# A graph network's edge rows: one column in sixteen looked up by ScalarE instead of gathered by GpSimd

### What does this kernel compute?

```python
def egnn_conv(x, src, dst, edge_attr, W_msg, W_edge, W_root, b):        # layers 1 and 2
    msg = x[src] @ W_msg + edge_attr @ W_edge
    agg = segment_max(msg, dst, num_segments=x.shape[0])
    agg = where(isneginf(agg), 0.0, agg)
    return agg + x @ W_root + b

h  = maximum(layernorm(x), 0.0)
c1 = leaky_relu(egnn_conv(h,  src, dst, edge_attr_32, W1_msg, W1_edge, W1_root, b1))
c2 = leaky_relu(egnn_conv(c1, src, dst, edge_attr_32, W2_msg, W2_edge, W2_root, b2))
x  = x + c2
h  = maximum(layernorm(x), 0.0)                                         # layer 3
w  = relu(edge_attr_17 @ W1.T + b1) @ W2.T + b2
agg = segment_sum(w * h[src], dst, num_segments=x.shape[0])
out = x + relu(h @ Ws.T + bs + agg @ Wn.T + bn)
```

### What does the change do?

An edge stage now works in groups of 16 columns: batches of 4 (`SB`), rings of 4 (`RING`), two groups in one body of the loop, 202 groups in a layer. GpSimd gathers 15 columns of a group. The rows of the last column come from `table_t`, a transposed table (96 partitions x 12,544 nodes, float32) that stays in SBUF: for each of the 128 edges ScalarE copies one float32 of each partition, at an offset from a register, into a column of `look_t`. TensorE transposes `look_t`, and ScalarE places the result in the rows' ring. VectorE packs the offsets of edge e and edge e + 64 into one word; ScalarE loads 16 such words into registers with one call and takes each apart with register arithmetic. The node stages also compute each table transposed, and ScalarE copies it to `table_t`.

To make room, `resid` and `digits` leave SBUF: inputs and residuals are loaded in small batches, and VectorE works out the digits of the destinations for each group. The multipliers are copied once a group. The hidden layer's bias and relu in layer 3 move from ScalarE to VectorE. Node tables and the output are stored in rows by node (`by_tile`), and the node numbers of the aggregates stay in SBUF.

```diff
-SB = 5
-RING = 3
-T = -(-E // (P * SB * RING)) * SB * RING
-ITERS = T // (SB * RING)
+SB = 4
+RING = 4
+COLS = SB * RING
+PAIRS = -(-E // (P * COLS * 2))
+ITERS = PAIRS * 2
+T = ITERS * COLS
+LOOK = COLS - 1
+TABLE_AT = 16512
+PACKED = P // 2
+SHARE = PACKED // RING
...
+        table_t = sb("table_t", [D, NPAD])
+        table_bytes = table_t[:, :].bitcast(U8)
...
+        look_t = sb("look_t", [D, 2, P])
+        look_bytes = look_t[:, :, :].bitcast(U8)
...
+        def gathers(r):
+            return SB - 1 if r == RING - 1 else SB
...
@@ sync
+            def load_idx(k, i, h):
+                sp.dma_start(look_idx[0:1, h, :], src[:, bass.ds(i * COLS + LOOK, 1)].rearrange("p o -> o p"),
+                             allow_slow_non_contiguous=True
+                             ).then_inc(idx_loaded[h], 16)
...
@@ gpsimd
-                        for c in range(SB):
+                            for c in range(gathers(r)):
+                                pool.indirect_dma_start(
+                                    rows_ring[:, r, c, :], None, table[k][:, :],
+                                    bass.IndirectOffsetOnAxis(ap=src_ring[:, r, c:c + 1], axis=0),
+                                ).then_inc(gathered[k][r], 16)
...
@@ tensor
+                if k in msg_t_ps:
+                    if k == 0 and not (first and q == 0):
+                        pe.wait_ge(table_t_ready[0], i * NRING + q)
+                    nc.tensor.matmul(msg_t_ps[k][0][0:D, :], MSG_W[k][:, :], feat_t[:, q, 0:HALF * P],
+                                     start=True, stop=True)
+                    last = nc.tensor.matmul(msg_t_ps[k][1][0:D, 0:(NB - HALF) * P], MSG_W[k][:, :],
+                                            feat_t[:, q, HALF * P:NB * P], start=True, stop=True)
...
+                def turn_lookups(i, h):
+                    pe.wait_ge(looked, k * ITERS + i + 1)
+                    if not (isinstance(i, int) and i == 0):
+                        pe.wait_ge(look_placed, k * ITERS + i)
+                    nc.tensor.transpose(look_ps[:, 0:D], look_t[:, h, :], ident[0:D, 0:D]
+                                        ).then_inc(look_turned, 1)
...
@@ scalar
+                def keep_table(i, q, banks):
+                    first_node = (i * NRING + q) * (NB * P)
+                    nc.scalar.copy(table_t[:, bass.ds(first_node, HALF * P)], banks[0][0:D, :])
+                    nc.scalar.copy(table_t[:, bass.ds(first_node + HALF * P, (NB - HALF) * P)],
+                                   banks[1][0:D, 0:(NB - HALF) * P]).then_inc(table_t_ready[k], 1)
...
+                def look_up(i, h, r):
+                    if r == 0:
+                        act.wait_ge(off_ready, k * ITERS + i + 1)
+                        if not (isinstance(i, int) and i < 2):
+                            act.wait_ge(look_turned, k * ITERS + i - 1)
+                        act.sem_inc(look_turn, 1)
+                    _, words = nc.values_load_multi_w_load_instructions(
+                        look_off[0:1, h, r * SHARE:(r + 1) * SHARE], engines=[mybir.EngineType.Activation],
+                        min_val=0, max_val=NPAD << 16, skip_runtime_bounds_check_because="two nodes in a word")
+                    most, why = (NPAD - 1) * 4, "every source is a node"
+                    for e, word in enumerate(words, r * SHARE):
+                        upper_node = word >> 16
+                        first_off = nc.s_assert_within(word - upper_node * 65536, 0, most,
+                                                       skip_runtime_bounds_check_because=why)
+                        second_off = nc.s_assert_within(upper_node * 4, 0, most,
+                                                        skip_runtime_bounds_check_because=why)
+                        act.compute_val(first_off + TABLE_AT)
+                        act.compute_val(second_off + TABLE_AT)
+                        nc.scalar.copy(look_bytes[:, h, 4 * e:4 * e + 4], table_bytes[:, bass.ds(first_off, 4)])
+                        at = 4 * (e + PACKED)
+                        last = nc.scalar.copy(look_bytes[:, h, at:at + 4], table_bytes[:, bass.ds(second_off, 4)])
+                    if r == RING - 1:
+                        last.then_inc(looked, 1)
+
+                def place(i):
+                    act.wait_ge(look_turned, k * ITERS + i + 1)
+                    if not (isinstance(i, int) and i == 0):
+                        act.wait_ge(scanned[k], i * RING)
+                    nc.scalar.copy(rows_ring[:, RING - 1, SB - 1, :], look_ps[:, 0:D]).then_inc(look_placed, 1)
+
+                def body(j, first, left):
+                    for h in range(2):
+                        i = j * 2 + h
+                        keep(i, h, first)
+                        for r in range(RING):
+                            if h + 1 < 2 * left:
+                                look_up(i + 1, 1 - h, r)
+                        place(i)
+
+                act.wait_ge(table_t_ready[k], NBATCHES)
+                for r in range(RING):
+                    look_up(0, 0, r)
+                pair_loop(act, body)
...
@@ vector
+                def offsets(i, h, nth):
+                    dve.wait_ge(idx_loaded[h], 16 * (k * PAIRS + nth + 1))
+                    if not (isinstance(i, int) and i < 2):
+                        dve.wait_ge(looked, k * ITERS + i - 1)
+                    v.tensor_scalar(look_off[0:1, h, :], look_idx[0:1, h, 0:PACKED], 2, None, ALU.logical_shift_left
+                                    ).then_inc(off_turn, 1)
+                    dve.wait_ge(off_turn, k * ITERS + i + 1)
+                    v.scalar_tensor_tensor(out=look_off[0:1, h, :], in0=look_idx[0:1, h, PACKED:P], scalar=16,
+                                           in1=look_off[0:1, h, :], op0=ALU.logical_shift_left,
+                                           op1=ALU.bitwise_or).then_inc(off_ready, 1)
```

More of the change, by code:

```diff
@@ L33 @@
 I32 = mybir.dt.int32
+U8 = mybir.dt.uint8
 P = 128
@@ L85, in gnn_program, with by_tile @@
         feat_dram = [dram(f"feat_dram{k}", [D, NPAD]) for k in range(3)]
-        node_row_dram = dram("node_row_dram", [HI, P], I32)
+        resid_dram = dram("resid_dram", [P, NT * D])
         running_v = running[0:P * T, :].rearrange("(p t) f -> p (t f)", p=P)
-        table_v = [t.rearrange("(p t) f -> p (t f)", p=P) for t in table]
-        node_row_v = node_row_dram.rearrange("h l -> (h l)").rearrange("(p t) -> p t", p=P)
+        def by_tile(rows):
+            return rows.rearrange("(t p) f -> p t f", p=P)
+        table_v = [by_tile(t) for t in table]
+        x_v = by_tile(x.rearrange("p (t f) -> (p t) f", f=D))
+        out_v = by_tile(out.rearrange("p (t f) -> (p t) f", f=D))
+        table_t = sb("table_t", [D, NPAD])
+        table_bytes = table_t[:, :].bitcast(U8)
         wt = {}
@@ L258, in tile_cols, with pair_loop, in_layer @@
             return banks[k // HALF][:, (k % HALF) * D:(k % HALF) * D + D]
[L260 to L264, removed]
+        def pair_loop(eng, body):
+            body(0, True, PAIRS)
+            with eng.Fori(1, PAIRS - 2) as j:
+                body(j, False, PAIRS)
+            body(PAIRS - 2, False, 2)
+            body(PAIRS - 1, False, 1)
+        def in_layer(k, transfers):
+            return (transfers + k * ITERS) * 16
+        def gathers(r):
+            return SB - 1 if r == RING - 1 else SB
         def node_loop(eng, body):
@@ L300, in node_cols, with node_tiles, load_x @@
             return bass.ds((i * NRING + q) * (NB * D), NB * D)
+        def node_tiles(i, q):
+            return bass.ds((i * NRING + q) * NB, NB)
         @block.sync
         def _(sp):
+            def load_x(k, i, q, first):
+                if k == 2 and not first:
+                    sp.wait_ge(node_act[2], (i - 1) * NRING + q + 1)
+                if k == 3 and not first:
+                    sp.wait_ge(store_ready[3], (i - 1) * NRING + q + 1)
+                if k == 3:
+                    sp.dma_start(flat(x_ring[:, q]), resid_dram[:, node_cols(i, q)]).then_inc(x_loaded[3][q], 16)
+                else:
+                    sp.dma_start(x_ring[:, q], x_v[:, node_tiles(i, q), :]).then_inc(x_loaded[k][q], 16)
             def node_phase(k):
                 def loads(i, q, first):
[L310 to L314, removed]
                     if not first:
@@ L319, in loads @@
                                  ).then_inc(prev_loaded[k][q], 16)
+                    if k > 1:
+                        load_x(k, i, q, first)
                 def stores(i, q, first):
@@ L376, in first_loads @@
                     sp.wait_ge(term_ready[k - 1], BATCHES)
+                    sp.wait_ge(off_ready, k * ITERS)
+                for h in range(2):
+                    load_idx(k, h, h)
                 for r in range(RING):
                     if k > 0:
-                        sp.wait_ge(gathered[k - 1][r], 16 * SB * ITERS)
+                        sp.wait_ge(gathered[k - 1][r], 16 * gathers(r) * ITERS)
```

(163 more changed lines are left out.)

263 lines of the change are left out of this document (108 added, 155 removed).

### Where does the old version spend its time?

How to read it: one execution, slowest core, us unless ns; L and a number is a source line. 1 busy time by engine, 2 the same in 40 slices (tenths; PEclk the granted TensorE clock), 3 DMA queues, 4 the chain that set the end, 5 groups by cost and what they waited for, 6 DMA issues and landing times.

```text
span 12695.0 us, 138414 instructions
## 1 busy us (share of the span) xinstructions
PE 7046.1 (56%) x26735; PEld 5555.0 (44%) x26735; DVE 5481.1 (43%) x13723; ACT 1285.4 (10%) x4110; POOL 9494.8 (75%) x9989
## 2 busy tenths in 40 slices
PE   5455455455455533333333333347777777777777
PEld 4444444444444533333333333335555555555555
DVE  6555555555555333333333333343333333333332
ACT  1000000000000000000000000011111111111111
POOL 5777777777777677777777777767777777777777
PEclk6555555555555555555555555555555555555555
DMA  3333333333333333333333333333333333333333
GB/s 114 92 92 92 92 92 92 92 92 92 92 92 92 107 92 92 92 92 92 92 92 92 92 92 92 92 106 86 86 87 86 87 87 86 86 87 86 87 87 93
DMA packets 980877, 1162.54 MB, mean 92 GB/s; under 512 B 504974, under 2 KB 752752, under 8 KB 980602
## 3 DMA queue, kind: packets, MB, share of 16 engines
q0 software_dynamic: 319200, 490.93, 19.0%
q1 hardware_dynamic: 661546, 671.36, 15.7%
q10 hardware_dynamic: 112, 0.04, 0.0%
HBM read 651.86 MB, written 509.46 MB: 91 GB/s over the span
## 4 chain that ended last, share of the span: by engine, by line
POOL 37%; issue 32%; DMA 15%; DVE 14%; POOLq 1%; PE 0%; DVEq 0%; ACT 0%; ACTq 0%; SPq 0%
POOL rows_ring L453 36%; DMA rows_ring<-table,src_ring 15%; DVE state_ring L979 10%; DVE rows_ring L964 4%; POOL agg L488 2%; POOLq L263 0%; PE bank L543 0%; DVEq L963 0%; PE bank L518 0%; DVE act_t L858 0%; DMA agg<-running,row_ring 0%; DMA resid<-in_x 0%; POOLq L451 0%; DMA fix_vals<-running,fix_row 0%; DMA running<-fix_vals,fix_row 0%
## 5 line engine op out<-in xcount | busy, mean ns | idle before, releaser
L453 POOL DMA_INDIRECT rows_ring<-table,src_ring x9675 | 9176.8, 949 | 3046.9 <-issue 2733.9
L598 PE MATMUL bank<-w_edge_sb,attr_ring 32*128 32x96 f32 x12900 | 3149.2, 426 | 2465.1 <-DMA attr_ring<-in_ea 2464.0
L964 DVE TENSOR_TENSOR rows_ring<-bank,rows_ring 128x480 f32<-128x480 f32 x1935 | 1272.3, 658 | 6407.8 <-DMA rows_ring<-table,src_ring 6407.8
L598 PEld LDWEIGHTS bank<-w_edge_sb,attr_ring 32*128 32x128 f32 x12900 | 2841.6, 324 | 2707.8 <-issue 2617.0
L979 DVE SCALAR_TENSOR_TENSOR state_ring<-state_ring,keep_ring,rows_ring 128x96 f32<-128x96 f32 x9675 | 3110.7, 322 | 445.2 <-DVE rows_ring L964 126.5
L616 PE MATMUL bank<-attr_ring,w_h_sb 18*96 18x512 f32 x1290 | 1297.2, 1106 | 931.5 <-DMA attr_ring<-in_ea 929.3
L606 PE MATMUL bank<-lo_hot,hi_hot 128*98 128x128 bf16 x3225 | 496.1, 318 | 2017.8 <-DVE hi_hot L958 2017.8
L629 PE MATMUL bank<-w_e_sb,hid_ring 97*128 97x96 f32 x6450 | 1579.1, 432 | 0.0
L629 PEld LDWEIGHTS bank<-w_e_sb,hid_ring 97*128 97x128 f32 x6450 | 1423.7, 329 | 178.8 <-issue 178.8
L606 PEld LDWEIGHTS bank<-lo_hot,hi_hot 128*98 128x98 bf16 x3225 | 360.2, 194 | 2173.4 <-DVE hi_hot L958 2173.4
L761 ACT ACTIVATE keep_ring<-keep_mul,far_below 128x5 f32 (+1 forms) x1290 | 385.5, 299 | 7627.8 <-DVE state_ring L979 7627.0
(11 more groups left out here) (101 smaller groups left out, 1070.5 us busy)
## 6 DMA issues: line engine op xcount, KB each, us to landing
running<-state_ring SPq DMA_DIRECT2D x1935, 240.0 KB, 2.0
rows_ring<-table,src_ring POOLq DMA_INDIRECT x9675, 2.5
attr_ring<-in_ea SPq DMA_DIRECT2D x1290, 80.0 KB, 2.2
src_ring<-in_src SPq DMA_DIRECT2D x1935, 2.5 KB, 1.7
attr_ring<-in_ea SPq DMA_DIRECT2D x645, 45.0 KB
feat_dram<-feat_t SPq DMA_DIRECT2D x42, 336.0 KB, 3.5
prev_t<-feat_dram SPq DMA_DIRECT2D x42, 336.0 KB, 3.7
table<-store SPq DMA_DIRECT2D x28, 336.0 KB, 2.3
```

The costliest lines, as they stand in the source:

```text
L453: pool.indirect_dma_start(rows_ring[:, r, c, :], None, table[k][:, :], bass.IndirectOffsetOnAxis(ap=src_ring[:, r, c:c + 1], axis=0),).the ...
L598: last = nc.tensor.matmul(term[r][:, c * D:c * D + D], attr_ring[0:DE0, r, c * P:c * P + P], w[:, :], start=True, stop=True)
L964: v.tensor_tensor(flat(rows_ring[:, r]), term[r][:, 0:BD], flat(rows_ring[:, r]), join).then_inc(combined[k], 1)
```

### How fast was the old version?

| | |
|---|---|
| time, median of 3 (lowest to highest) | 12691.53 us (12690.26 to 12695.6) |
| profiled execution: its own time, its span | 12696.8 us, 12695.0 us |
| busy: GpSimd, TensorE, VectorE, ScalarE | 75%, 56%, 43%, 10% of the span |
| chain that ended last: GpSimd, issue, DMA, VectorE | 37%, 32%, 15%, 14% |
| granted TensorE clock | 0.503 of full speed |

### What happened to the run time?

Change in run time: +15.5%.

The changed kernel takes 14,661.03 us (median of 4, 14,653.91 to 14,675.18) against 12,692.44 us before: a ratio of 1.1552 with a 95% interval of 1.1532 to 1.1572, or 1,969 us more.

A forecast was written before the change was run, and what follows sets the result against it. GpSimd's row gathers, one every 1.25 us, were taken to bound the kernel, with ScalarE's lookups hidden under them. 12,692 - 730 for fewer gathers + 90 for visible extras gave 12,050 us, between 11,950 and 13,500.

The forecast's parts named there:

- The saving: GpSimd's gathers in the edge stages: 585 fewer at 1.247 us each, worth 730 us.
- The price of the rest: About 20 us at each layer's start, some 40 us of products and copies for transposed tables; 90 us in the sum.
- the price of the lookups: ScalarE's 128 small copies a group: about 100 ns each if register work runs ahead, 13 us, hidden under 18.7 us of gathers.
- The way to the slower side: ScalarE's loads, arithmetic and copies add up: 196 ns a lookup, 25.1 us a group, 15,840 us; chance of slower 0.36.
- the break-even: ScalarE's time for a group at which the gain is gone: near 19.9 us, 6% above what the gathers take.

### Why was the prediction wrong?

The prediction was 12,050 us, a gain, with a chance of 0.36 for a loss; the kernel took 14,661 us. The main cause of the slowdown is the work of taking two node numbers out of one word, on ScalarE's sequencer (ACTq), under which the trace has the register loads of 1.02 us and the register instructions of 0.18 us. With one ready offset in each word, and twice the register loads, the same lookups took 12,309 us, 3.0% less than the kernel before; packed they took 14,661 us.

- The saving was right. The prediction took 585 gathers at 1.247 us out, 730 us. With the lookups at constant offsets, so that ScalarE is not the limit, the kernel took 11,965 us, 732 us less than before (12,697 us in that comparison).
- The price of the rest was too high for a ScalarE that keeps up: 90 us were added for transposed tables and the start of each layer, and with constant offsets about none of it is left in the total. Outside the stretches from a layer's first gather to its last the time there grew by 27 us, from 573 to 600, and inside them it fell by 759. In the changed kernel the part outside grew by 66 us.
- The step that failed is the price of the lookups: "about 100 ns for one of the small copies if the register work runs ahead of the engine, 13 us a group, which hides under the gathers". The copies are as estimated: 0.095 us apart at constant offsets, in the median. The condition, that the register work runs ahead of the engine, did not hold. A pair of copies 0.095 us apart takes 0.19 us, but in the changed kernel the register instructions (L885) start 0.258 us apart in the median, 0.180 us each and 0.078 from the end of one to the next, and so do the pairs: 0.26 us a pair, 16.6 us a group. About the same 0.078 us follows a register instruction of 0.144 us (0.222 a pair) and one of 0.037 us (0.115 from start to start). That it is the handing over of the two copies, which stand between two register instructions in the program, is the author's reading.
- With the sequencer behind the engine, loads and loop turns were not hidden. Four loads of 16 words, 1.0 to 1.3 us each, came on top in full, and so did the turn of the loop, about 2.6 us in two groups. That is 23.1 us a group against 18.7 for its gathers. Where the register work was light, three of the four loads of a group were, in the median, hidden but for 0.4 us or less: kept beside copies at constant offsets, the loads left 11,991 us, and with one addition a pair 11,985 us. In both kernels the gathers set the time. So the loads and the arithmetic are not two independent terms: the arithmetic decides whether the loads are hidden.
- Of the arithmetic, the shift by 16 costs 1,338 us more than a multiplication (13,323 us with one in its place). The register instruction took 0.18 us with it, 0.14 without, and 0.04 where it held two additions; no view shows why the shift takes longer.
- The turn of the loop is worth 394 us for half of the turns (14,267 us). For all of them that makes an estimate of about 790 us; the 291 gaps of 2.6 us in the trace make 760.
- The way to the slower side was named rightly: loads, arithmetic and copies add up and ScalarE becomes the bound, with the break-even near 19.9 us a group. Its price, 196 ns a lookup from a lone copy, was near the measured 23.1 / 128 = 180 ns, but for another reason, so that it came near is luck: the copies do overlap, and the sequencer is what costs. The break-even held: 19.3 us a group (one number in a word) was faster than before, 20.9 us (a multiplication for the shift) slower. No row of the kernel before showed the price of a register load or operation, and the range, which ended at 13,500 us, should have reached this case.

That the order of the steps (the looked-up column placed last) sets the time is excluded by the kernel with constant offsets, which keeps that order and took 11,965 us. Not tried: the full arithmetic with no loads. By the pairs' 16.6 us and 1.6 for the rest it would, as an estimate, come out close to the gathers' 18.7.

### What carries over to other kernels?

Where an engine makes many small instructions at register addresses, count two budgets, the engine's and its sequencer's. Here a pair took 0.19 us of the one and 0.258 of the other, and the longer one set the pace. What the sequencer had left hid register loads: with a register instruction of 0.035 us a pair (one addition) three of the four loads of a group left ScalarE idle for 0.02 us or less in the median, with one of 0.180 us each of the four left 1.02 to 1.24. By these numbers there was room for at most 0.19 - 0.08 = 0.11 us of register work for a pair of copies. Have another engine prepare the offsets so that nothing but an addition is left; here packing two values into a word to save loads cost more than it saved, once it had to be undone with a shift. The gap between break-even and the estimated time, here 19.9 against 18.7 us a group, says how little may go wrong.

### What did the runs show of the hardware?

- A load of 16 registers from SBUF took ScalarE's sequencer 1.02 us in the median and up to 1.3 in nearly all cases of the changed kernel. It showed as a gap of 0.2 to 0.4 us in the median where ten copies, 0.095 us apart, started while it ran (loads kept beside constant offsets), and as one of 1.0 to 1.3 us where one or none did (the changed kernel).
- ScalarE's fused register instruction took 0.18 us for the six operations with the shift, 0.14 with a multiplication for it and 0.04 for two additions; one addition alone, a plain register instruction, took 0.035. With two copies between one fused instruction and the next, 0.078 to 0.079 us passed from its end to the next one's start in each of the three kernels, in the median.
- The turn of ScalarE's loop, with about 409 instructions in its body, took about 2.6 us in the changed kernel. The instruction queue q14 moved 12.43 MB in the changed kernel and 0.40 MB with constant offsets, where the body has some 273 instructions and the gap before `keep_ring` was 0.3 us at most. With the loads kept beside constant offsets the body has some 297 instructions: its 97 turns in layer 2 took 2.9 us each, those in the other layers up to 0.3, and q14 moved 4.40 MB. Halving the turns of the changed kernel's loop took 394 us away, with 11.21 MB on q14. Why a turn is short in one kernel or layer and long in another is not shown.
- A named releaser can be one that was met long before: the 2.6 us were put down to VectorE's scan.
